# Last layer: four tiles by TensorE in every third step; all message phases: one reduction for both halves of a step

### Which function is being tuned?

```python
# second layer, DEPTH = 4 rounds
w = kernel_net(edge_attr).reshape(-1, 16, 16)      # one 16x16 matrix an edge
for i in range(4):
    msg = jnp.einsum('ei,eio->eo', nodes[src], w)  # gather, then a small product
    agg = jax.ops.segment_sum(msg, dst, num_segments=n) * inv_deg
    nodes = gelu(agg + nodes @ root_W[i] + root_b[i])
...
# last layer
w = (relu(efeat @ W1 + b1) @ W2 + b2).reshape(E, 16, 16)
msg = jnp.einsum('ei,eio->eo', h[src], w)
agg = jax.ops.segment_sum(msg, dst, num_segments=N)
out = agg / jnp.maximum(deg, 1.0)[:, None] + bias
```

### What was edited?

In phases 1 to 4 and 7 `message` no longer runs once for each half, over 1,024 products a partition, but once a step, in the turn of the second half, over the 2,048 products of both halves; the products stand in one buffer. The first `scale` of a step waits for the one sum of the step before, and `turn_in` waits for one count a step. In phase 7 every third step (b = 2) gathers four tiles on TensorE and four by GpSimd instead of three and five; the fourth tile takes PSUM bank 5, so the running sums that are turned back move to bank 7, `turn_in` of that phase then also waits for the copy of the step before, and ScalarE copies and stores one turn earlier.

```diff
 def tiles_by_pe(p, b=0):
     if plain(p):
         return 6 if b == 2 else 5
+    if p == L3 and b == 2:
+        return 4
     return 2 if p == 1 else 3
 
 
...
         at[0] = 0
 
         hb = [take(CH) for _ in range(3)]
-        prod = [take(2 * CH) for _ in range(2)]
+        prod = take(4 * CH)
         m6 = [take(CH // 2, R6).bitcast(bf16) for _ in range(2)]
         h1 = [take(CH) for _ in range(2)]
         h3 = h1
         keys = [take((6 if b == 2 else 5) * P // 2).bitcast(f16) for b in range(3)]
         hot = [take(NG * (6 if b == 2 else 5) * P // 2).bitcast(bf16) for b in range(3)]
-        apart = take(NG * 3 * P // 2).bitcast(bf16)
+        apart = take(NG * 4 * P // 2).bitcast(bf16)
         picked = take(6 * GF)
         msg = [take(RW) for _ in range(3)]
         run = [take(P) for _ in range(3)]
...
         ps_xt = bank(7, RW + P)[:, RW:RW + P]
 
         def ps_out(p):
-            return bank(7, CH)[:, 2 * RW:3 * RW] if p == 1 else bank(5, RW)
+            return bank(7, CH)[:, 2 * RW:3 * RW] if p in (1, L3) else bank(5, RW)
 
         def ps_g(p, b, k):
 
-            first = (((0, 1), (2, 3), (4, 6))[b] if plain(p) else (6,))[k // 3]
+            first = (((0, 1), (2, 3), (4, 6))[b] if plain(p) else (6, 5))[k // 3]
             return psum[:, first * CH + (k % 3) * GF:first * CH + (k % 3 + 1) * GF]
 
         def ps_picks(p, b, k, n):
-            first = (((0, 1), (2, 3), (4, 6))[b] if plain(p) else (6,))[k // 3]
+            first = (((0, 1), (2, 3), (4, 6))[b] if plain(p) else (6, 5))[k // 3]
             return psum[:, first * CH:first * CH + n * GF].rearrange("p (k f g) -> p k f g", f=F, g=GROUP)
 
         ps_t, ps_o = bank(4), bank(5)
...
                 act.dma_start(h2_d[bass.ds(s_ * 2 + h, 1), :, :].rearrange("o p n -> (o p) n"), hb[q]).then_inc(n_stored[q], 16)
 
             def hots_apart(p):
-                m = tiles_by_pe(p)
-
                 def stage(s_, h, b, r):
+                    m = tiles_by_pe(p, b)
                     act.wait_ge(key_loaded[b], (turns(p, r, b) + 1) * 16)
                     if started(s_, 1) or p > 2:
                         act.wait_ge(hot_ready, s_ + steps_before(p))
...
                 return stage
 
             def hots(p):
-                m = tiles_by_pe(p)
-
                 def stage(s_, h, b, r):
+                    m = tiles_by_pe(p, b)
                     act.wait_ge(apart_ready, s_ + S * ((p - 2) if p < L2 else DEPTH - 1) + 1)
                     if started(s_, 3) or p > 1:
                         act.wait_ge(picks_ready, s_ + (steps_before(p) - 2))
...
                     act.wait_ge(w_ready, s_ * 2 + (halves_before(L3) + h - 1))
                 s.activation(h3[h][:, 0:CH // 2], ps_h1[:, 0:CH // 2], ACT.Relu).then_inc(h3_ready, 1)
 
-            half_steps(act, [(relu3, 2, None), (hots_apart(L3), 0, 0), (copy_y(L3), 12, 0), (hots(L3), 1, 0), (store_y(L3), 13, 0)])
+            half_steps(act, [(relu3, 2, None), (hots_apart(L3), 0, 0), (copy_y(L3), 11, 0), (hots(L3), 1, 0), (store_y(L3), 12, 0)])
             fn(fs[:, 3, :], fs[:, 2, :], ACT.Sqrt)
             fn(st[:, 3, :], st[:, 2, :], ACT.Sqrt)
 
...
                         pe.wait_ge(pick_done, n + 1)
                         sent = xg3[:, b, :]
                     else:
-                        pe.wait_ge(msg_ready, s_ * 2 + halves_before(p) + 2)
+                        pe.wait_ge(msg_ready, s_ + (halves_before(p) // 2 + 1))
                         sent = msg[b]
                     if started(s_, 1) or p > 1:
                         pe.wait_ge(scan_done, n)
-                        if p == 1:
+                        if p in (1, L3):
                             pe.wait_ge(y_copied, n)
                     if p == 1:
                         pe.wait_ge(xt_copied, s_ + 1)
...
                         dve.wait_ge(pick_done, s_ + steps_before(p) + 1)
                     dve.wait_ge(w_ready, q + 1)
                     if started(s_, 1) or p > 1:
-                        dve.wait_ge(msg_ready, q - 1)
+                        dve.wait_ge(msg_ready, s_ + halves_before(p) // 2)
                     x_rows = xg3[:, b, h * TPC * F:(h + 1) * TPC * F].rearrange("p (k i) -> p k i", i=F)
-                    v.tensor_tensor(prod[h].rearrange("p (k o i) -> p k o i", i=F, o=F),
+                    v.tensor_tensor(prod[:, h * 2 * CH:(h + 1) * 2 * CH].rearrange("p (k o i) -> p k o i", i=F, o=F),
                                     ps_w[h].rearrange("p (k o i) -> p k o i", i=F, o=F),
                                     x_rows.unsqueeze(2).broadcast_to([P, TPC, F, F]), ALU.mult).then_inc(w_free, 1)
 
                 def message(s_, h, b, r, p=p):
-                    q = s_ * 2 + (halves_before(p) + h)
-                    dve.wait_ge(w_free, q + 3)
+                    dve.wait_ge(w_free, s_ * 2 + (halves_before(p) + 4))
                     if started(s_, 3):
                         dve.wait_ge(in_ready, s_ + (steps_before(p) - 2))
-                    v.tensor_reduce(msg[b][:, h * TPC * F:(h + 1) * TPC * F].rearrange("p (k o) -> p k o", o=F),
-                                    prod[h].rearrange("p (k o i) -> p k o i", i=F, o=F), X, ALU.add).then_inc(msg_ready, 1)
+                    v.tensor_reduce(msg[b].rearrange("p (k o) -> p k o", o=F),
+                                    prod.rearrange("p (k o i) -> p k o i", i=F, o=F), X, ALU.add).then_inc(msg_ready, 1)
 
                 def scan(s_, h, b, r, p=p):
                     n = s_ + steps_before(p)
...
                 if plain(p):
                     half_steps(dve, [(hots, 0, 0), (pick, 4, None), (scan, 8, 1)])
                 elif p == L3:
-                    half_steps(dve, [(scale, 4, None), (pick, 2, None), (message, 4, None), (scan, 8, 1)])
+                    half_steps(dve, [(scale, 4, None), (pick, 2, None), (message, 4, 1), (scan, 8, 1)])
                 elif hots_by_act(p):
-                    half_steps(dve, [(scale, 2, None), (pick, 0, None), (message, 2, None), (scan, 6, 1)])
+                    half_steps(dve, [(scale, 2, None), (pick, 0, None), (message, 2, 1), (scan, 6, 1)])
                 else:
-                    half_steps(dve, [(scale, 4, None), (hots, 0, 0), (pick, 2, None), (message, 4, None), (scan, 9, 1)])
+                    half_steps(dve, [(scale, 4, None), (hots, 0, 0), (pick, 2, None), (message, 4, 1), (scan, 9, 1)])
                 if p < L2:
                     dense()
                     done(v.tensor_tensor(N2, DENSE, over_h(nb[:, B_ROOT + p - 1, :]), ALU.add))
```

### What did one profiled run look like?

The page is one execution under the profiler, slowest core; times in us unless marked ns, Lnnn a source line. Parts: engine busy times, 40 slices in busy tenths (PEclk is TensorE's granted clock), DMA queues, the critical chain, the costliest instruction groups (busy, mean ns, idle before and its releaser), DMA issues. The chain is left out here.

```text
span 6669.6 us, 149783 instructions
## 1 busy us (share of the span) xinstructions
PE 5497.2 (82%) x42095; PEld 4016.5 (60%) x42095; DVE 5941.2 (89%) x6933; ACT 3096.4 (46%) x5301; POOL 4881.3 (73%) x4609
## 2 busy tenths in 40 slices
PE   6676767677765799996999799979996987968885
PEld 3343433343433577775888588858885987945553
DVE  8999999999999777776999699969997987959996
ACT  5666666666665433333444344434442000025553
POOL 7888777777776677776777677767776776757775
PEclk8989898988897899998999899989998998979998
DMA  5444444444444333333444344434443332322221
GB/s 168 162 161 160 159 158 162 158 162 158 158 158 146 102 105 105 104 105 78 118 116 117 82 117 117 118 82 117 117 118 72 79 71 61 78 39 54 53 53 34
DMA packets 821080, 747.22 MB, mean 112 GB/s; under 512 B 307526, under 2 KB 568513, under 8 KB 820732
## 3 DMA queue, kind: packets, MB, share of 16 engines
q1 hardware_dynamic: 447868, 346.14, 19.6%
q10 hardware_dynamic: 237552, 311.17, 13.2%
q0 software_dynamic: 135568, 88.78, 8.4%
HBM read 427.70 MB, written 317.85 MB: 112 GB/s over the span
## 5 line engine op out<-in xcount | busy, mean ns | idle before, releaser
L617 POOL DMA_INDIRECT xg<-node_table,idx x3166 | 2994.8, 946 | 1154.3 <-issue 881.9
L955 PE MATMUL psum<-kw_sb,arena 128*128 128x256 f32 x6464 | 1734.5, 381 | 0.3 <-DVE arena L1310 0.3
L890 PE MATMUL psum<-arena 128*128 128x144 bf16 x22410 | 1529.3, 227 | 191.4 <-ACT arena L748 124.9
L890 PEld LDWEIGHTS psum<-arena 128*128 128x128 bf16 x22410 | 1447.0, 98 | 299.8 <-issue 242.4
L1319 DVE TENSOR_REDUCE arena<-arena 128x64 f32<-128x1024 f32 x1010 | 1221.6, 1210 | 167.0 <-PE psum L911 166.7
L552 POOL DMA_INDIRECT xg<-in_x_rep,idx x808 | 1142.7, 1414 | 249.9 <-issue 223.1
L1310 DVE TENSOR_TENSOR arena<-psum,xg 128x1024 f32<-128x1024 f32 x1010 | 1222.0, 1210 | 96.3 <-PE psum L957 77.7
L955 PEld LDWEIGHTS psum<-kw_sb,arena 128*128 128x128 f32 x6464 | 1041.8, 191 | 344.2 <-issue 97.8
L826 PE MATMUL psum<-arena,wa_sb 128*128 128x512 f32 x808 | 572.1, 847 | 490.4 <-DVE arena L1097 485.4
L757 ACT COPY arena<-psum 128x128 f32<-128x128 f32 x707 | 185.9, 263 | 1597.1 <-PE psum L932 1577.5
L1121 DVE TENSOR_TENSOR_SCAN arena<-arena 128x1026 f32<-128x1026 f32 x404 | 905.5, 2283 | 0.3 <-issue 0.3
(11 more groups left out here) (216 smaller groups left out, 6105.9 us busy)
## 6 DMA issues: line engine op xcount, KB each, us to landing
softmax_sums<-arena ACTq DMA_DIRECT2D x202, 1024.0 KB, 5.9
arena<-edge_hidden SPq DMA_DIRECT2D x606, 256.0 KB
arena<-start_mask SPq DMA_DIRECT2D x202, 256.0 KB, 3.7
edge_hidden<-arena ACTq DMA_DIRECT2D x202, 256.0 KB
xg<-node_table,idx POOLq DMA_INDIRECT x3166
running_sums<-arena ACTq DMA_DIRECT2D x707, 64.0 KB
arena<-src_key SPq DMA_DIRECT2D x404, 96.0 KB
arena<-ef_parts SPq DMA_DIRECT2D x1212, 21.0 KB
```

The source lines that it names most:

```text
L617: pool.indirect_dma_start(xg3[:, b, k * F:(k + 1) * F], None, tables[p], bass.IndirectOffsetOnAxis(ap=idx3[:, b, k:k + 1], axis=0)).then_i ...
L890: last = te.matmul(ps_g(p, b, k), hot[b][:, (j * m + k) * P:(j * m + k + 1) * P], xs[part][:, j * GF:(j + 1) * GF], start=(j == 0 and part ...
L955: last = te.matmul(o, hb[q][:, k * P:(k + 1) * P], kw3_sb[:, :], start=True, stop=p == 1)
```

### How fast was the old version?

| | value |
|---|---|
| time, median of 3 runs | 6670.39 us (6665.58 to 6670.67) |
| the profiled execution: its time, its span | 6671.39 us, 6669.6 us |
| VectorE (DVE) busy | 5941.2 us, 89% |
| TensorE matmul (PE) busy | 5497.2 us, 82% |
| GpSimd (POOL) busy | 4881.3 us, 73% |
| ScalarE (ACT) busy | 3096.4 us, 46% |
| granted TensorE clock, mean | 0.923 of full speed |
| `scale`, DVE L1310 | 1010 times, 1210 ns |
| `message`, DVE L1319 | 1010 times, 1210 ns |
| indirect DMA by GpSimd, L617 | 3166 times, 946 ns |

### What was predicted before the run?

The prediction took a one-step loop through VectorE and TensorE to bound rounds two to four of the second layer, and VectorE's own work the last layer. 6670 + 224 - 28 = 6866 us, range 6815 to 6905.

### Did it help?

Run time went up by 2.9%.

The changed kernel takes 6866.59 us (median; 6864.67 to 6869.51) against 6670.53 us (6665.58 to 6674.18) for the kernel before: 1.0293 times, 95% interval 1.0278 to 1.0308. It is slower by 2.9%.

What follows compares the result with a forecast made beforehand.

Steps and rivals of the forecast that it cites:

- The loop in rounds two to four: Second layer: scale, pick, merged sum, scan, transpose, weights, scale close a one-step loop; the step grows 0.74 us to 6.99.
- Its terms: Rounds two to four, in us: 2.77 scale to scan, 1.07 merged sum, 0.52 to transpose, 0.06 to weights, 2.57 to scale.
- The sum: Forecast total: 0.74 us more in 303 steps, +224 us, round one unchanged, last layer 28 us back: 6866 us.
- The last layer: The pick's 0.35 us wait goes and VectorE sets the step, 6.34 to 6.05 us; 101 steps give back about 28 us.
- The way to the other side: Rounds two to four: TensorE reaches its transpose late enough to absorb the scan's delay, about 6642 us; chance of faster 0.05.

### Why was the prediction right, and where its terms were off?

The change made the kernel slower by 2.9% (6866.59 against 6670.53 us) because the merged sum delays the scan in rounds two to four of the second layer, and TensorE there asks for the scan's result one turn later, ahead of the next weights. Those rounds went from a mean of 689 to 766 us each, 230.9 us in all. With the scan put ahead of the merged sum in VectorE's order, and nothing else touched, the kernel took 6637.05 us; with the sum kept ahead and TensorE's transpose moved one step later (ScalarE's copy and store of its result with it) it took 6640.99 us in one run; with sums by halves in those rounds alone 6636.38 us. So neither the merged sum nor its buffer costs anything there; its place ahead of a scan that TensorE asks for in the next turn does.

- **The loop in rounds two to four.** Forecast: the step grows from 6.25 to 6.99 us, since scale, pick, merged sum, scan, transpose and weights close a loop that had only 0.38 us to spare, and the scan comes 1.07 us later. Measured from the first to the last scale of round two (100.5 steps): 628.4 us before, 6.25 a step, and 702.1 us after, 6.99 a step; rounds three and four 7.00 and 7.02. The loop was the right one: in most steps of the changed kernel TensorE's weight load waited 0.62 us for the scan and VectorE 0.97 us for the weights, where before TensorE worked without a gap. (Of the 0.38 us, 0.05 us pass between a scan's end and the transpose that waits for it in most steps of the changed kernel; so some 0.33 us were to spare.)
- **Its terms.** The scan came 1.07 us later, as estimated (3.84 us behind the scale, 2.77 before). The forecast of 6.99 us still hides two misses that cancel, which is luck. The term from the first weight load to the scale, read as 2.57 us, measured 2.48 us, so the shortest steps take 6.92 us; and in round two every third step takes 7.13 us, in rounds three and four of each three steps one takes 7.13 us and one 7.03 us, which the forecast did not have. The extra time lies between the scan and the weights, where in just these steps the trace has additional register instructions of TensorE's own queue (last section).
- **The sum.** +224 us was forecast for the three rounds, 0.74 us times 303; they lost 230.9 us. Round one was forecast unchanged and took 2.8 us less. That the forecast total, 6866 us, fell within 1 us of the measured one is luck as well: the rounds lost 7 us more than forecast, and the last layer gave back 6 us more.
- **The last layer.** Forecast: 28 us back, VectorE alone setting 6.05 us a step. Measured: 33.9 us, 6.02 us a step. The mechanism held: the 0.35 us wait ahead of the pick is gone, and VectorE is busy 603 of 610 us. (The step forecast, 6.34 to 6.05 us, times 101 makes 29 us, not 28.) The estimates were off in both directions: counted from scan to scan, a step with three tiles takes 5.85 us (the forecast's terms make 5.93), one with four 6.36 (6.29 by its terms). The forecast saw that GpSimd issues nearly as long but put no price on it: with the merged sum and three tiles kept, GpSimd's five fetches of 1.25 us set the step and the kernel took 18.5 us more, so the fourth tile brought about half of the gain.
- **The way to the other side.** It was that TensorE reaches its transpose late enough to hide the delay, at about 6642 us. It did not, as the kernel stood; when the transpose was moved one step later, the time came to 6640.99 us.
- **What the merging could have saved.** The Trainium skill says in Perfetto Trace Analysis, section Optimizing Scalar/DVE Operations, that each VectorE operation on SBUF carries about 60 ns of its own, and that grouping helps "if the engine is saturated". The trace agrees on the size: from its start to the next instruction's a single sum takes 1.126 us and the merged one 2.193 us, so merging saves 0.06 us a step. It fits the condition too: in rounds two to four TensorE sets the step, and there the merged sum gained nothing in any order (6637.05 against 6636.38 us with sums by halves).
- **Why the scan could not pass the sum.** The Trainium skill says in PSUM — Partial Sum Buffer, section Engine vs sequencer instructions, that VectorE's queue is strictly first in, first out. The traces agree: the scan needs nothing of that turn's sum, yet it starts only as the sum ends (at 3909.50, behind a sum that began at 3907.31 and is 2.28 us long).

### What carries over to other kernels?

Before two operations of an in-order engine are joined, follow what stands behind the place where the joined one lands, and compare its delay with the slack of whoever waits for that: here 1.07 us against 0.38 us. In this kernel a loop through two engines set the step though neither was busy all the time (TensorE 88%, VectorE 79% in round three after), and the remedy was one entry's place in an order, not less work. Where two engines are nearly level, relieving one uncovers the other: in the last layer the merged sum by itself brought 16.4 us of 33.9, as GpSimd then held the step.

### What was not expected of the hardware?

In rounds two to four of the changed kernel the steps are not equal. In round two every third takes 7.13 us and the others 6.92 us; in rounds three and four the steps repeat 7.13, 6.92 and 7.03 us. The difference lies between the scan and the weights: 0.59 us from the scan's start to the first weight load in one step (3909.50 to 3910.09), 0.80 us in the next (3916.42 to 3917.22), 0.71 us in the steps of the middle kind. For such a transpose the profile can name the wait as issue alone, but the trace shows more: `half_steps` repeats a loop body of three steps, and lines such as L929 and L951 wait for a count that depends on the loop's counter. In the 0.80 us steps TensorE's queue has a register instruction of L929 ahead of the transpose and one of L951 ahead of the weights, in the 0.71 us steps the one of L951, in the others neither. The view counts those of L951 in a round, in round two and then in round three; half of them stand between a scan and the weights, 30 and 60, and the other half at the weights of the first halves:

```profile
L951 PEldq FUSED_REGOPS  x60: 37/51/70, 3154.5 to 3770.2; - x60
```

```profile
L951 PEldq FUSED_REGOPS  x120: 42/42/65, 3917.0 to 4542.4; - x120
```

The 30 and the 60 are all of the longer steps; that they cause the 0.1 to 0.2 us is argued and not shown, as no run took them away. The kernel before has as many (60 and 120). There, where TensorE had no gaps, the steps were 6.25 us without such a pattern. TensorE's gaps of 0.62 us a step left its granted clock as it was, 0.96 in round three of both kernels.
